# A modulation row broadcast by ScalarE copies instead of by a fourfold transfer

## The edit

SyncE now fetches the gb row into one buffer of 256 words on each partition, `mod_gb`, and ScalarE copies it into the four row groups of the batch's `h2` buffer (`gains`). The copy stands in ScalarE's program behind the scaling of the expert weights (L792) and ahead of the first `tanh`; for the last batch it stands ahead of `silu_g`. The scatter waits for the copy, where it waited for the transfer. SyncE's transfer waits for the copy of the batch before, where it waited for the scatter of two batches before.

```diff
@@ -40,7 +40,7 @@
 EXPERT_WORDS = 8320
 STAGE = (M * E * F + FC * E * C) // B
 HW = TAPS + T
-SPARE_AT = 12064
+SPARE_AT = 12320
 ARENA = 16000
 S = 64.0
 S2 = S * S
@@ -400,6 +400,7 @@
         mixer_end = at[0]
         mod_ga = place(at, [C])
         mod_cs = place(at, [2, C])
+        mod_gb = place(at, [C])
         h2_tsb = place(at, [M, T])
         w_stage = place(at, [STAGE])
         dead_end = at[0]
@@ -457,7 +458,7 @@
         assert at[0] <= dead_end
         table_dve, table_ok, padding_ok, padded = map(sem, ("table_dve", "table_ok", "padding_ok", "padded"))
         zeroed, free_ok = sem("zeroed"), sem("free_ok")
-        last_gain = sem("last_gain")
+        gain_ok = count("gain_ok", 1)
         last_scaled, last_shifted = sem("last_scaled"), sem("last_shifted")
 
         dve_settled, pool_settled = sem("dve_settled"), sem("pool_settled")
@@ -551,11 +552,6 @@
                                      mod_rows[bass.ds(b, 1), C:3 * C].to_broadcast([P, 2 * C])
                                      ).then_inc(cs_in.sem, 16)
 
-                    def gain_rows(rows, k, signal):
-
-                        sp.dma_start(rows[:, :, GAIN:ROW],
-                                     mod_rows[bass.ds(k, 1), 3 * C:4 * C].unsqueeze(1).to_broadcast([P, J, C])
-                                     ).then_inc(signal, 16)
 
                     if has(b):
                         scale_rows()
@@ -563,16 +559,10 @@
                         x1_ok.wait(sp, c)
                         sp.dma_start(out[bass.ds(c * T, T), :].rearrange("(j p) c -> p j c", p=P),
                                      X[:, bass.ds(c * J, J), :]).then_inc(stored, 16)
-                        if not final(c):
-                            wait_scattered(sp, c - 2, 1 - s)
-                            gain_in.wait(sp, c - 1)
-                            if isinstance(c, int) and c == 1:
-                                sp.wait_ge(spare_out, 16 * 6)
-                            gain_rows(h2[1 - s], c, gain_in.sem)
-                    if final(b):
-                        u_lo.wait(sp, b)
-                        ssq_ok.wait(sp, b)
-                        gain_rows(h2_last, b, last_gain)
+                        gain_ok.wait(sp, c - 1)
+                        gain_in.wait(sp, c - 1)
+                        sp.dma_start(mod_gb, mod_rows[bass.ds(c, 1), 3 * C:4 * C].to_broadcast([P, C])
+                                     ).then_inc(gain_in.sem, 16)
 
                 sp.dma_start(X[:, J:2 * J, :], x[T:2 * T, :].rearrange("(j p) c -> p j c", p=P)
                              ).then_inc(x_in.sem, 16)
@@ -648,10 +638,7 @@
                         slot_ok.wait(pool, d)
                         tagged.wait(pool, d)
                         prob_ok.wait(pool, d)
-                        if final(d):
-                            pool.wait_ge(last_gain, 16)
-                        else:
-                            gain_in.wait(pool, d)
+                        gain_ok.wait(pool, d)
                         settle()
                         scatter(buffer, pieces)
 
@@ -726,6 +713,12 @@
                         nc.scalar.activation(rows[:, j, 0:C], flat(X[:, bass.ds(k * J + j, 1), :]), ACT.Identity,
                                              scale=r2[:, j:j + 1], bias=off2[:, j:j + 1]).then_inc(normed2.sem, 1)
 
+                    def gains():
+
+                        gain_in.wait(act, c)
+                        nc.scalar.activation(rows_of(c, 1 - s)[:, :, GAIN:ROW], mod_gb.unsqueeze(1).to_broadcast([P, J, C]),
+                                             ACT.Copy).then_inc(gain_ok.sem, 1)
+
                     def silu_g(m):
                         projected.wait(act, b, 2 * M + m + 1)
                         u_lo.wait(act, b - 1)
@@ -757,6 +750,8 @@
                     if has(d):
                         spread_ok.wait(act, d)
                         nc.scalar.activation(flat(spread), flat(spread), ACT.Tanh, scale=0.5).then_inc(tanh_s.sem, 1)
+                    if final(c):
+                        gains()
                     if has(b):
                         for m in range(M):
                             silu_g(m)
@@ -790,6 +785,8 @@
                         nc.scalar.activation(WEH[:, bass.ds(b * STAGE, STAGE)], w_stage, ACT.Copy,
                                              scale=S).then_inc(stage_scaled.sem, 1)
                         nc.scalar.activation(w_stage, w_stage, ACT.Copy, scale=S).then_inc(stage_scaled.sem, 1)
+                    if has(c) and not final(c):
+                        gains()
                     if has(a):
                         tanh(0)
                         silu(0)
```

## The computation

```python
mod = (silu(c) @ wmod).reshape(16, 6, 1, 256)       # sa, ca, ga, sb, cb, gb for each of 16 sequences
h = layernorm(x) * (1 + ca) + sa
x = x + ga * attn(h)                                # gated recurrence: projections, conv, scan, RMS, Wo
h = layernorm(x) * (1 + cb) + sb
x = x + gb * ffn(h)                                 # top-2 of 8 experts for every token
# x: [16, 512, 256] float32; gb: one row of 256 for each sequence of 512 tokens
```

## Where the time went without the edit

| | |
|---|---|
| time, median of 3 runs (lowest, highest) | 953.5 us (949.58, 954.46) |
| profiled execution: its own time / its span | 948.44 us / 946.6 us |
| busy over the span: PE, DVE, ACT, POOL | 829.0, 726.8, 406.2, 533.6 us |
| busy from 200 to 300 us: PE, DVE, ACT, POOL | 90.88, 94.73, 61.80, 70.83 us |
| granted TensorE clock from 200 to 300 us | 0.97 |
| share of the DMA engines' time from 200 to 300 us | 0.68 |

### Its profile

The page is one execution under the profiler, slowest core; times in us unless marked ns, Lnnn a source line. Parts: engine busy times, 40 slices in busy tenths (PEclk is TensorE's granted clock), DMA queues, the critical chain, the costliest instruction groups (busy, mean ns, idle before and its releaser), DMA issues. The chain is left out here.

```text
span 946.6 us, 24337 instructions
## 1 busy us (share of the span) xinstructions
PE 829.0 (88%) x6272; PEld 626.6 (66%) x6273; DVE 726.8 (77%) x2252; ACT 406.2 (43%) x721; POOL 533.6 (56%) x418
## 2 busy tenths in 40 slices
PE   4699998989899898999730799999999999999995
PEld 2355555556555554565520689989999999999994
DVE  3678988999999999989855457777777777777673
ACT  3166655766566567655410223232333333333231
POOL 1023467767677677666554156555555555555555
PEclk9699999999999999999755799999999999999998
DMA  5511365656666656535568467777777777777675
GB/s 157 143 62 64 82 196 179 169 159 136 185 168 174 178 195 143 168 130 164 150 194 307 111 121 145 137 137 142 147 140 138 135 138 136 146 143 138 134 126 69
DMA packets 108462, 139.22 MB, mean 147 GB/s; under 512 B 10240, under 2 KB 93440, under 8 KB 108432
## 3 DMA queue, kind: packets, MB, share of 16 engines
q0 software_dynamic: 30688, 52.45, 26.2%
q1 hardware_dynamic: 55040, 57.02, 25.0%
q10 hardware_dynamic: 22704, 29.41, 10.0%
HBM read 72.15 MB, written 66.69 MB: 147 GB/s over the span
## 5 line engine op out<-in xcount | busy, mean ns | idle before, releaser
L1349 POOL DMA_INDIRECT out_x<-arena x142 | 229.5, 1616 | 199.7 <-DMA out_x<-arena 88.4
L643 POOL DMA_INDIRECT sorted_x<-arena x128 | 131.9, 1030 | 44.6 <-issue 43.8
L1491 PE MATMUL bank<-WEH,arena 128*128 x568 | 154.8, 273 | 1.7 <-DVE arena L1433 1.7
L1475 PE MATMUL bank<-arena,WEH 128*128 128x256 f16 x568 | 155.7, 274 | 0.0
L1476 PE MATMUL bank<-arena,WEH 128*128 128x256 f16 x568 | 155.7, 274 | 0.0
L1477 PE MATMUL bank<-arena,WEL 128*128 128x256 f16 x568 | 155.6, 274 | 0.0
L1493 PE MATMUL bank<-WEH,arena 128*128 x568 | 154.8, 273 | 0.0
L1492 PE MATMUL bank<-WEL,arena 128*128 x568 | 154.8, 273 | 0.0
L1389 ACT ACTIVATE arena<-bank 128x512 f32<-128x512 f32 x142 | 83.3, 597 | 115.7 <-PE bank L1477 97.6
L1379 ACT ACTIVATE arena<-bank 128x512 f16<-128x512 f32 x71 | 42.4, 597 | 188.9 <-PE bank L1462 188.9
L1181 PE MATMUL bank<-arena,WFL 128*128 128x512 f16 x256 | 98.6, 385 | 0.0
(11 more groups left out here) (202 smaller groups left out, 1831.1 us busy)
## 6 DMA issues: line engine op xcount, KB each, us to landing
arena<-sorted_x ACTq DMA_DIRECT2D x71, 260.0 KB
arena<-sorted_x SPq DMA_DIRECT2D x71, 256.0 KB
X<-in_x SPq DMA_DIRECT2D x16, 512.0 KB, 12.4
arena<-in_w ACTq DMA_DIRECT2D x16, 512.0 KB, 4.3
out_x<-X SPq DMA_DIRECT2D x16, 512.0 KB, 4.3
arena<-mod_rows SPq DMA_DIRECT2D x16, 512.0 KB, 11.3
arena<-mod_rows SPq DMA_DIRECT2D x16, 256.0 KB, 3.4
sorted_x<-arena SPq DMA_DIRECT2D x5, 516.0 KB, 6.1
```

What stands on the lines that cost most here:

```text
L643: pool.indirect_dma_start(sorted_x, bass.IndirectOffsetOnAxis(ap=slots_b[s][:, i:i + 1], axis=0), buffer[:, i % J], None).then_inc(scatter ...
L1349: pool.indirect_dma_start(out, bass.IndirectOffsetOnAxis(ap=index[s][:, t:t + 1], axis=0), yo[s][:, t], None, compute_op=ALU.add).then_inc ...
L1475: nc.tensor.matmul(dst, WEH[:, cols], xh[s][:, m], start=m == 0, stop=False)
L1491: nc.tensor.matmul(dst, gh[r][:, f, tok], WEH[:, cols], start=f == 0, stop=False)
```

## Timing with the edit

Change in run time: +10.7%.

The changed kernel took 1054.74 us (median of four runs, 1052.94 to 1056.24) against 953.0 us for the kernel before, measured beside it: a ratio of 1.1068, interval 1.1037 to 1.1099. That is 102 us slower. The profiled execution has a span of 1053.8 us.

The account below looks back on a forecast made before the run. In the mixer VectorE was busy 94.73 of 100 us, TensorE 90.88; ScalarE feeds both. Delay of 2.8 to 4.9 us a batch gives 42 to 73 us over fifteen, less 5 to 10 returned: 1000 us, range 966 to 1028.

Parts of the forecast that it names:

- where and how: In the mixer, ScalarE waits right after L792, delaying gate, h2 transposes and next normalised rows; VectorE and TensorE stall.
- the landing: Arrival of the 128 KB gb row, issued at about 254.05 us: forecast at 257.5 to about 259.5 us.
- the stand: ScalarE's wait at the new copy, after L792, until the transfer lands: 5.4 to 7.5 us a batch.
- a place where the delay could vanish: Strongest opposing case: the delay disappears into ScalarE's 66.7 us wait for scatters at L726; kernel about 950 us.
- a source of 5 to 10 us of gain: Less DMA traffic may return 5 to 10 us, estimated from the 66.7 us L726 waits on scatters.
- the absorption: ScalarE's waits at L745 and L737, 32.6 and 22.9 us, absorb some of the delay: 3.7 us a batch.

## Afterwards

### Why the direction was right and the size wrong

**The main cause, shown.** ScalarE executes in order, and the change put a wait for a transfer in its middle, 174.5 us over 15 batches, ahead of the `tanh`, `silu` and h2 copies that VectorE and TensorE need. The transfer is issued only behind the h2 of the same batch, so that the wait closes a ring, and a batch takes 34.8 us instead of 27.0 in the mean of the mixer, 109.6 us over 14 batches. With nothing changed but an earlier issue of the transfer, the kernel took 925.18 us, a ratio of 0.9764 to before instead of 1.1068; with the copy moved behind the urgent work, 946.37 us, a ratio of 1.0005.

**Right: where and how.** The prediction said that ScalarE would stand for the landing right after it had scaled the expert weights, that the gate, the h2 transposes and the normalised rows would be late, and that VectorE and TensorE would stall for it. The waits show it for the first two: TensorE stands for the h2 copies for 100.2 us, and VectorE, with the gate, for the `silu` for 76.7 us. No engine is recorded as waiting for the normalised rows.

**Nearly right: the landing.** Forecast was that the 128 KB land 3.4 to 5.4 us after their issue; the copy started 5.7 us after it in the mean of the 15 waits. With the transfer issued ahead of the 512 KB store it started 3.5 us after, so 2.2 us were the price of the place behind the store. The Trainium skill, "DMA: Bandwidth & Descriptors", section "Queues, rings and completion order", states that each DMA engine consumes the descriptors of a ring in ring order; the trace agrees, with 5.7 us behind the store and 3.5 ahead of it.

**Right by net, read the wrong way: the stand.** Forecast were 5.4 to 7.5 us a batch; ScalarE stood for 11.6. The prediction took from the trace of before that ScalarE reaches the copy 2.0 us ahead of the issue; it came 5.9 us ahead of it in the mean, and that is most of the difference. What had held it up on the way there, its wait of 66.7 us for scatters, went to nothing. The standing that is new is 174.5 - 66.7 = 107.8 us, 7.2 a batch, inside the forecast for a reason that the forecast did not have. The prediction gave that same 66.7 us as a place where the delay could vanish, and as a source of 5 to 10 us of gain. It did vanish, and ScalarE gained nothing by it, since what it did not wait there it waited at the copy.

**Wrong, and the step that failed: the absorption.** The prediction subtracted 3.7 us a batch, 55.5 in all, as the waits at `silu` and `tanh`, 32.6 and 22.9 us, "can absorb some". They absorbed nothing in sum: that at `silu` fell to 0.4 us, but that at `tanh` rose to 60.7. The trace shows why. TensorE, late with the scores because of ScalarE's late h2 copies, is late with the projection behind them, and the second `tanh` stands for that projection, for 3.89 us in one step. So the slack that stood in ScalarE's list was a wait for an engine that is itself delayed. The lower clock of the next paragraph has a part in it: with TensorE kept busy, the wait at `tanh` was 31.8 us, so that the two waits together were 32.2 us, 23 less than before and not 55.5. Without the subtraction, the prediction's own terms, 5.4 to 7.5 us and a copy of 1.05, over 15 batches, give 97 to 128 us; measured were 102. That this sum holds the measured loss is in part luck: 25.6 us of the 102 go with the lower clock, which the sum does not have, and the lighter traffic may have given back more than the 5 to 10 us that were forecast.

**Missed, and put at nothing: TensorE's clock.** TensorE stands for 6.3 us a batch ahead of the scores. In one step, behind a stand of 7.7 us, the granted clock was 0.50 for about 8.6 us, the 1.2 GHz level, and a 512-column matmul took 0.63 us instead of 0.38; from 200 to 300 us the granted clock is 0.81 in the mean, where it was 0.97. Keeping TensorE busy with useless matmuls brought the score matmuls from 362 to 272 ns, the granted clock of that stretch to 1.00, and took 25.6 us off the loss. The Trainium skill, "TensorE: Matmul & The Clock Gate", section "Part 1: The HAM clock gate (the "warmup" mystery)", says that "the default state is throttled, and activity releases the throttle"; this trace agrees, with 0.81 where TensorE stood and 1.00 where it was kept busy.

**What stays open.** With the transfer issued earlier the kernel is 2.4% faster than before, 22.3 us of 946.43. In its trace the DMA share from 200 to 300 us is 0.49 instead of 0.68, ScalarE's wait for scatters 56.1 us instead of 66.7, and the granted clock 1.00 instead of 0.97. That fits the smaller transfer; but the kernel with the copy moved down has the same smaller transfer and was only as fast as before (a ratio of 1.0005). No run took the smaller transfer apart from the other differences, so the cause of this gain is argued and not shown.

### What to carry to other kernels

Before a wait is given to an engine that works in order, compare when the engine arrives there with when the transfer is issued, and ask what the issue itself waits for: if it waits for work of the same batch, the batch waits for itself, and the remedy is an earlier issue or a later copy. Slack seen in an engine's waits absorbs a delay only if the one it waits for is not delayed by the same cause; in the ring of this kernel, two such waits grew from 55.5 to 61.1 us. And price a new stand of TensorE with the clock behind it: here, where it stood for 7.7 us, the matmuls that followed took 0.63 us instead of 0.38 until the clock rose again.

### What the runs showed of the hardware that was not expected

A copy of 128 x 1024 elements on ScalarE in every batch, 1.05 us each and 16 in all, did not keep the kernel from becoming faster: with the copy, the smaller transfer and its early issue it took 925.18 us, less than the 946.43 us of the kernel before. What the copy costs by itself is not shown, as the smaller transfer came with it. And a transfer of 128 KB reached its user 3.5 us after its issue, in the mean, ahead of a 512 KB store on the same queue, and 5.7 us behind it.
